# The normalisation of finished attention rows goes from ScalarE to GpSimd, and the last head's column-sum broadcast moves up by one score tile

### What does this kernel compute?

```python
def attention(x, w_qkv, w_o):                 # x: (4, 1024, 512), 16 heads of 128
    qkv = jnp.einsum('bsh,hf->bsf', x, w_qkv).reshape(b, s, 3, 16, 128)
    q, k, v = (qkv[:, :, r].transpose(0, 2, 1, 3) for r in range(3))
    probs = softmax(jnp.einsum('bhqd,bhkd->bhqk', q, k) / sqrt(128))
    values = jnp.einsum('bhqk,bhkd->bhkd', probs, v)   # column sums of probs times v
    return jnp.einsum('bsf,fh->bsh', values.transpose(0, 2, 1, 3).reshape(b, s, 2048), w_o)

x = layernorm(x + attention(x, w_qkv, w_o))   # the normalisation that the change moves
x = layernorm(x + moe_ffn(x))                 # 32 experts, 4 a token, and a shared expert
```

### Which lines change?

For halves 0 to 5 GpSimd itself multiplies and shifts the four tiles, directly behind the roots and before its subtraction for V; ScalarE no longer does so at the first tile of the next head. Halves 6 and 7 stay with ScalarE. The DMA queue waits for GpSimd's count for halves 0 to 5, and ScalarE's count starts at half 6. In the last head `spread` stands behind the score tile `t` = 3 instead of `t` = 4, on TensorE and VectorE alike. The separate semaphore of `twice` is folded into `pool_s`, whose counts rise by one.

```diff
-    pool_c = sem("pool_c")
+    pool_c, pool_ln = sem("pool_c"), sem("pool_ln")
-    pool_tw = sem("pool_tw")
     def spread_at(i, s):
-        return 4 if is_last(i) and s == 1 else 3
+        return 3
-    def written(i, s):
-        return finished(i, 0) if s == 1 else finished(i - 1, 1) if isinstance(i, int) else None
         # DMA queue: swap(b, s)
-                on_sp.wait_ge(act_ln, T * (b - 1) + j + 1)
+                on_sp.wait_ge(pool_ln, T * (b - 1) + j + 1)
         # DMA queue: store_x(c), c = 6, 7
-            on_sp.wait_ge(act_ln, TT * (c + 1))
+            on_sp.wait_ge(act_ln, TT * (c - 5))
         # GpSimd
         def scale_x(c):
             on_pool.wait_ge(act_q, 2 * TT * (c + 1))
-            on_pool.wait_ge(act_ln, TT * (c - 1))
+            on_pool.wait_ge(pool_ln, TT * min(c - 1, 6))
...
+        def write_x(c):
+            on_pool.wait_ge(scaled, c + 1)
+            for j in range(TT):
+                at = (c % 2) * TT + j
+                pool.tensor_scalar(y_sb[:, at], y_sb[:, at], n_scale[:, c % 2, j:j + 1], n_shift[:, c % 2, j:j + 1],
+                                   ALU.mult, ALU.add).then_inc(pool_ln, 1)
         # GpSimd: pair(i)
                 if finished(i, s) is not None:
                     scale_x(finished(i, s))
+                    write_x(finished(i, s))
                 if not is_last(i):
                     lo_w(n + 2, V)
         # ScalarE: pair(i)
                     if t in READ_AT and finished(i, s) is not None:
                         read_x(finished(i, s), [READ_AT.index(t)])
-                    if t == 0 and written(i, s) is not None:
-                        write_x(written(i, s))
         # TensorE: turn(c, j), c = 6, 7
-                on_pe.wait_ge(act_ln, TT * c + j + 1)
+                on_pe.wait_ge(act_ln, TT * (c - 6) + j + 1)
```

More of the change, by code:

```diff
@@ L597, in _ @@
         sp.wait_ge(act_s, 3)
-        sp.wait_ge(pool_s, 2)
+        sp.wait_ge(pool_s, 3)
         load_expert(0)
@@ L754, in _ @@
         pool.wait_ge(pe_o, T * PAIRS)
-        pool.tensor_tensor(twice[:], ident[0:2 * E, 0:E], ident[0:2 * E, E:2 * E], ALU.add).then_inc(pool_tw, 1)
+        pool.tensor_tensor(twice[:], ident[0:2 * E, 0:E], ident[0:2 * E, E:2 * E], ALU.add).then_inc(pool_s, 1)
         for h in range(2):
@@ L1702, in logit_rows @@
             on_pe.wait_ge(act_l, share(c) + 1)
-            on_pe.wait_ge(pool_tw, 1)
+            on_pe.wait_ge(pool_s, 1)
             for j in range(TT):
@@ L1765, in down @@
             if n == 0:
-                on_pe.wait_ge(pool_s, 2)
+                on_pe.wait_ge(pool_s, 3)
             on_pe.wait_ge(dve_h, IC * (n + 1) - 1)
```

### What did one profiled run look like?

How to read it: one execution, slowest core, us unless ns; L and a number is a source line. 1 busy time by engine, 2 the same in 40 slices (tenths; PEclk the granted TensorE clock), 3 DMA queues, 4 the chain that set the end, 5 groups by cost and what they waited for, 6 DMA issues and landing times.

```text
span 2730.8 us, 41944 instructions
## 1 busy us (share of the span) xinstructions
PE 2701.4 (99%) x12882; PEld 2234.2 (82%) x12882; DVE 2194.2 (80%) x3193; ACT 1534.1 (56%) x2627; POOL 786.2 (29%) x753
## 2 busy tenths in 40 slices
PE   8999999999999999999999999999999999999998
PEld 7888888887888888888888888888887778888887
DVE  6988888888888888888888888888888787533346
ACT  5655555567555666665555657655555432255434
POOL 2222222233222222332222223322221110356521
PEclk9999999999999999999999999999999999999999
DMA  3111111113111111121111112211110231388954
GB/s 120 39 37 37 35 35 38 35 31 115 35 35 35 41 36 35 50 97 36 37 35 35 36 37 66 81 35 38 39 46 16 86 120 43 108 242 253 248 160 154
DMA packets 209639, 193.51 MB, mean 71 GB/s; under 512 B 14620, under 2 KB 162076, under 8 KB 209552
## 3 DMA queue, kind: packets, MB, share of 16 engines
q1 hardware_dynamic: 199056, 180.47, 20.9%
q0 software_dynamic: 10496, 12.02, 2.3%
HBM read 166.41 MB, written 36.18 MB: 74 GB/s over the span
## 4 chain that ended last, share of the span: by engine, by line
PE 90%; DVE 4%; issue 2%; ACT 2%; POOL 1%; DMA 0%; SPq 0%; ACTq 0%; DVEq 0%; POOLq 0%
PE banks L1827 35%; PE banks L1842 24%; PE banks L1871 12%; PE banks L1749 5%; PE banks L1798 5%; PE banks L1811 3%; PE banks L1758 2%; PE banks L1852 1%; PE banks L1785 1%; PE banks L1673 0%; ACT y_sb L817 0%; DVE colsum L1371 0%; DVE neg_max L1357 0%; PE banks L1726 0%; DVE folded L1386 0%
## 5 line engine op out<-in xcount | busy, mean ns | idle before, releaser
L1827 PE MATMUL banks<-xt,w_sb 128*128 (+1 forms) x4608 | 1108.5, 390 | 6.8 <-DVE xt L1457 6.6
L1827 PEld LDWEIGHTS banks<-xt,w_sb 128*128 128x128 f32 x4608 | 865.7, 188 | 187.9 <-POOL w_sb L649 7.2
L983 ACT ACTIVATE rows_a<-banks,neg_max 128x1024 f32<-128x1024 f32 x512 | 572.5, 1118 | 697.7 <-DVE neg_max L1357 695.1
L1357 DVE TENSOR_REDUCE neg_max<-banks 128x1 f32<-128x1024 f32 x512 | 625.6, 1222 | 223.4 <-PE banks L1842 213.4
L1842 PE MATMUL banks<-qk 128*128 128x512 f32 x3072 | 780.4, 390 | 2.9 <-ACT rows_a L983 2.9
L1842 PEld LDWEIGHTS banks<-qk 128*128 128x128 f32 x3072 | 577.1, 188 | 123.5 <-ACT rows_a L983 3.7
L1371 DVE SCALAR_TENSOR_TENSOR colsum<-rows_a,inv,colsum 128x1024 f32<-128x1024 f32 x448 | 616.6, 1376 | 17.9
L649 POOL TENSOR_TENSOR w_sb<-raws,w_sb 128x512 fp32r<-128x512 f32 x192 | 249.4, 1299 | 659.3 <-ACT w_sb L923 659.3
L1871 PE MATMUL banks<-wo_sb,val 128*128 128x512 f32 x1536 | 372.5, 391 | 0.6
L1871 PEld LDWEIGHTS banks<-wo_sb,val 128*128 128x128 f32 x1536 | 285.7, 188 | 68.4 <-DVE y_sb L1413 8.1
L660 POOL TENSOR_TENSOR cs<-folded,cs 64x1024 fp32r<-64x1024 f32 x63 | 152.5, 2421 | 418.8 <-ACT cs L964 418.7
(11 more groups left out here) (200 smaller groups left out, 2458.2 us busy)
## 6 DMA issues: line engine op xcount, KB each, us to landing
raws<-in_w_qkv SPq DMA_DIRECT2D x192, 256.0 KB, 2.9
wo_raw<-in_w_o SPq DMA_DIRECT2D x64, 256.0 KB, 2.8
y_sb<-in_x SPq DMA_DIRECT2D x32, 256.0 KB, 3.9
raw_own<-in_w_gate SPq DMA_DIRECT2D x16, 512.0 KB, 5.0
raw_own<-in_w_up SPq DMA_DIRECT2D x16, 512.0 KB, 5.5
raw_own<-in_w_down SPq DMA_DIRECT2D x16, 512.0 KB, 6.6
raws<-in_xT SPq DMA_DIRECT2D x25, 256.0 KB, 3.0
x_wide<-y_sb SPq DMA_DIRECT2D x24, 256.0 KB, 3.6
```

What stands on the lines that cost most here:

```text
L983: act.activation(ex[:, t % 2], p_s[:, t % 2], ACT.Exp, bias=neg_max[:, t % 2], accum_out=rowsum[:, t % 2]).then_inc(act_e, 1)
L1357: dve.tensor_reduce(neg_max[:, t % 2], p_s[:, t % 2], AX_X, ALU.max, negate=True)\
L1827: ins = pe.matmul(p_g[:, g % 2], w_sb[:, a, r, c], xt_part(batch_par, b, c, half * NB, NB), start=(c == 0 and (a, b) == PASSES[0]), stop=( ...
```

### How long did it take before?

| | |
|---|---|
| median of 3 runs | 2731.92 us (2731.81 to 2732.55) |
| the profiled execution | 2732.57 us, span 2730.8 us |
| TensorE busy | 2701.4 us, 99% |
| VectorE busy | 2194.2 us, 80% |
| ScalarE busy | 1534.1 us, 56% |
| GpSimd busy | 786.2 us, 29% |
| chain that ended last | TensorE 90%, VectorE 4%, ScalarE 2%, issue 2%, GpSimd 1% |

### What did the forecast say?

The prediction took TensorE, busy for 99% of the span, to set the time in attention. From 2731.9 it took 3.5 us for the broadcast's six waits, giving 2728.4 us, range 2726.2 to 2731.4.

### Did it help?

Change in run time: -0.25%.

| | before | after |
|---|---|---|
| median, 14 runs each | 2733.22 us | 2726.45 us |
| ratio | | 0.9975 (95%: 0.9968 to 0.9981) |
| span of the profiled execution | 2730.8 us | 2723.8 us |
| TensorE's share of the chain that ended last | 90% | 94% |
| ScalarE busy | 1534.1 us | 1520.8 us |

The change made the kernel 6.8 us faster (5.2 to 8.7 us by the interval). The forecast was 3.5 us.

What follows compares the result with a forecast made beforehand.

Steps and rivals of the forecast that it cites:

- Which wait goes: In attention, TensorE's column-sum broadcast: its six waits for GpSimd's subtraction, 3.5 us, belong to the six half batches ScalarE normalises.
- What it is worth: On TensorE in attention: without ScalarE's 2.92 us the column-sum broadcast should come on time, about 3.5 us saved.
- GpSimd has room: Ahead of GpSimd's subtraction for V: four tiles take 5.2 us at most, half estimated; V done between 617 and 620.
- The last head: The broadcast one tile earlier fits into TensorE's 2.60 us idle gap behind ScalarE and gives 0 to 0.7 us.
- The way to a slower end: GpSimd's tile takes 2.6 us, pushing column sums back about 4 us in six heads; near 2754 us; chance of slower 0.05.
- the place of the harm: In ScalarE's order: its four tiles, 2.92 us, stand ahead of the copies of column sums the broadcast needs.

### Why the prediction had the cause right and the gain at half its size

The main cause of the 6.8 us: ScalarE's four normalisation tiles, 2.92 us, stood six times in front of work that TensorE needed, and TensorE waited about 1.15 us each time. Without them attention ahead of the last head is 6.9 us shorter in the trace. With the tiles done twice the heads were longer by 2.96 and 2.95 us a time in the first batch, so beyond its slack ScalarE's time there goes one for one to TensorE.

The size was half, and that the time of 2726.45 us lies within the stated range (2726.2 to 2731.4) is partly luck: the kernel before took 2733.22 us in these runs and not the 2731.92 that the sum starts from, and from there the same gain ends near 2725.2, outside. The ratio of 0.9975 is faster by 0.25%; to more than 0.2% the forecast gave a chance of 0.08.

- **Which wait goes** (said: the broadcast's six waits for GpSimd's column-sum subtraction belong to the six half batches). Right: all six stood in the heads in which ScalarE wrote a half batch, and none of them is left after the change.
- **What it is worth** (said: the six listed waits, 3.5 us). This step failed; the term measured 6.9 us. For the first batch, 2.28 us against 1.16 us listed (0.70 + 0.46), the rest is of two kinds. First, a listed wait is the idle time between two matmul records and leaves out the restart. Undisturbed, the broadcast starts 0.16 us before the modelled end of the scores and takes 0.61 us; after the wait of 0.70 us it took 0.73 us, so the wait cost 1.0 us. Second, the same 2.9 us delayed other work of ScalarE and VectorE, on which TensorE lost 0.36 us at the output product (its weight loads stood idle for 0.44 us) and 0.20 us at a projection (its weight loads stood idle for 0.29 us behind VectorE's subtraction), by how far the same instructions start later than with the change. Neither is in the list of the matmuls' waits. What is left of the 2.28, 0.56 us, is the restarts of the two waits.
- **GpSimd has room** (said: 5.2 us at most for four tiles, half of that likely, and done with V between 617 and 620 us). Right in the part that mattered, though half was too little: the tiles took 774 ns in the median and 1.74 us at the longest, 4.01 us for the four in the first half batch and 3.04 in the second, and V was done at 619.49 in a trace that runs 1.0 us later than that of before. The forecast left out GpSimd's subtraction for the output weights, 2.27 us between V and the column sums; with it the column sums were ready at 624.54 for a broadcast at 625.33. With the tiles left out altogether attention was only 0.76 us shorter.
- **The last head** (said: the earlier broadcast fits into a gap, 0 to 0.7 us). It does fit: the gap of 2.60 us became a wait of 1.79 us, the broadcast and the scores. But this step failed too, as there was a loss and no gain: the last head took 55.51 and 55.53 us in two kernels with the new place, and 55.02 in each of two kernels with the old one. VectorE multiplies V by the broadcast's result (1.27 us) one tile earlier, the next exponential comes 1.20 us later in the head, and TensorE then waits 0.25 us for ScalarE. In the trace of before the head took 56.13, because the granted clock was 0.50 for 3.4 us in it; the move seems to gain there, and does not. With the broadcast put back alone the kernel was still 6.0 us faster than before.
- **The way to a slower end** (said: 2.6 us a tile on GpSimd would push the column sums back by 4 us a head). It did not come about, since a tile took 0.77 us. The 4 us do not follow from the trace of before either. GpSimd's subtraction for V began there at 613.07; with 10.4 us of tiles ahead of it, it would end at 624.76, 2.6 us behind the 622.13 at which the column sums began, and with 2.28 us for the output weights in between the delay is 4.9.

What the forecast took as the place of the harm, ahead of the copies of the column sums, is only one of several. With ScalarE keeping the tiles but doing them behind its exponentials of score tile 3, the broadcast's waits were gone too and yet nothing was gained (ratio 1.0004, 0.9994 to 1.0013): TensorE then waited 0.93 us at a projection and 1.56 us at the output product. Only the head without output weights to round had room for them at that place (33.10 us, undisturbed). Taking the tiles off ScalarE avoids both. Whether other places in ScalarE's program would have done as well was not tried.

The Trainium skill's page "GPSIMD Engine Reference", section 4.1, says that operations of one input run on GpSimd at roughly line rate while those of two inputs are about twice as slow as VectorE's. The trace agrees on two inputs: GpSimd's subtraction on 128x512 took 1297 ns, VectorE's addition on that shape (one input from the matmuls' banks) 680 ns, and a tile of one input took GpSimd 774 ns in the median.

### What carries over to other kernels?

Where one engine bounds a loop, price a disturbance by the distance between the same instruction of neighbouring rounds, not by the list of waits: before the change the two heads took 33.95 and 34.81 us beside neighbours of 33.1 to 33.2, about 2.4 us a batch and 7 in all three, while the list had 3.5. A short block on an engine that is 56% busy can be on the path when its program is in order and the engine that sets the time wants what stands behind the block; moving it within the same program may only choose another victim, and an engine idle at that moment takes it for almost nothing.

### What did the runs show of the hardware?

When VectorE and GpSimd each ran an operation on two SBUF operands at once, here the one that started later was stretched. VectorE's folding of the column sums took 1.21 us with GpSimd idle before the change, and after it, begun 0.03 us behind GpSimd's subtraction for V, 2.34 us:

```profile
652.55 1.29 POOL L644 TENSOR_TENSOR w_sb<-raws,w_sb 128x512 fp32r<-128x512 f32 x1
652.58 2.34 DVE L1387 TENSOR_TENSOR folded<-folded,colsum 64x1024 f32<-64x1024 f32 x1
```

The other way round, in the head before, the folding began 0.08 us ahead of GpSimd's subtraction for the output weights in the trace of before (619.76 and 619.84): it kept its 1.21 us, and GpSimd's took 2.28, against 1.36 in the mean. The stretched folding cost little, since GpSimd's subtraction of the column sums behind it started at 656.09, still 1.24 us earlier than before. Without the tiles on GpSimd the folding took 1.21 us again, and that head 33.26 us and not 33.47. The Trainium skill's page "SBUF — State Buffer", section "Who interferes with whom", says that a VectorE instruction with two SBUF inputs contends with a GpSimd instruction that reads SBUF; the 2.34 us agree.

TensorE's clock fell for single stretches of 3.4 or 6.8 us, to 0.50 or 1.2 of its 2.4 GHz, inside the program: one of 3.4 us, begun while TensorE stood idle for 2.60 us, lies in the last head of the kernel before and is worth about 1.1 us there, and two lie in the third batch of the kernel with ScalarE's tiles twice. Kernels that differ by a few microseconds are better compared over stretches in which their clock was the same.
